# Two of the four X tiles of the first normalisation move from ScalarE to VectorE

**Profiler page.** One profiled execution on the slowest core, in us unless ns is written; L12 is line 12 of the kernel. 1 busy time (PEld: TensorE's weight loads), 2 busy tenths in 40 slices (PEclk: granted clock), 3 DMA queues, 4 the chain that ended last, 5 costly groups with the idle time before them and its releaser, 6 DMA issues.

```text
span 867.5 us, 15810 instructions
## 1 busy us (share of the span) xinstructions
PE 831.5 (96%) x6016; PEld 780.1 (90%) x6016; DVE 670.6 (77%) x1649; ACT 508.7 (59%) x1071; POOL 189.8 (22%) x156
## 2 busy tenths in 40 slices
PE   6879999999999999999999999999999999999885
PEld 6769999989899998989999898999989899998874
DVE  4865978787787878878787887878788797877654
ACT  3537457393755739375573937647393764739352
POOL 2410222221122322112232211223221122322100
PEclk9989999999999999999999999999999999999978
DMA  9052051606125150512415051151705116100001
GB/s 281 5 84 38 20 79 49 99 13 122 14 62 85 49 98 6 118 24 56 92 50 97 3 123 22 54 93 49 98 1 130 19 51 96 49 2 1 25 1 48
DMA packets 145451, 52.26 MB, mean 60 GB/s; under 512 B 118240, under 2 KB 136800, under 8 KB 145376
## 3 DMA queue, kind: packets, MB, share of 16 engines
q1 hardware_dynamic: 143520, 49.17, 28.4%
q10 hardware_dynamic: 1856, 2.10, 0.7%
HBM read 42.87 MB, written 8.39 MB: 59 GB/s over the span
## 4 chain that ended last, share of the span: by engine, by line
PE 76%; ACT 12%; POOL 6%; DVE 3%; issue 2%; DMA 1%; ACTq 0%; POOLq 0%; DVEq 0%
PE ps L1099 69%; POOL square_sum L431 5%; ACT square L602 3%; ACT expo L557 2%; PE ps L1196 2%; PE ps L1171 2%; ACT att_hi L568 2%; PE ps L1142 2%; ACT expo L562 1%; ACT hid_hi L589 1%; ACT hid L591 1%; DMA adj_sb<-in_adj_dram 1%; PE ps L1217 1%; ACT z L581 1%; ACT X_pair L517 0%
## 5 line engine op out<-in xcount | busy, mean ns | idle before, releaser
L517 ACT ACTIVATE X_pair<-resid,shift,rstd 128x256 f32<-128x256 f32 x64 | 33.2, 590 | 148.9 <-POOL shift L442 148.9
L440 POOL TENSOR_TENSOR rstd<-var_eps,minus_half 128x4 f32<-128x4 f32 x16 | 30.4, 1901 | 260.3 <-DVE var_eps L874 260.3
L1099 PE MATMUL ps<-edge_hi,incT 128*128 128x256 f32 (+1 forms) x512 | 86.3, 289 | 0.9 <-DVE edge_lo L800 0.7
L1099 PE MATMUL ps<-node_hi,inc 128*128 128x256 f32 (+1 forms) x512 | 83.8, 285 | 1.7 <-ACT node_hi L607 1.7
L1099 PE MATMUL ps<-edge_lo,incT 128*128 128x256 f32 x512 | 83.7, 284 | 0.0
L1099 PE MATMUL ps<-node_lo,inc 128*128 128x256 f32 x512 | 82.1, 283 | 0.0
L693 DVE TENSOR_TENSOR att_lo<-expo,att_hi 128x512 fp32r<-128x512 f32 x64 | 73.6, 1188 | 4.2 <-ACT att_hi L568 3.6
L1099 PEld LDWEIGHTS ps<-edge_hi,incT 128*128 128x128 f32 x512 | 71.2, 190 | 4.0 <-issue 0.9
L1099 PEld LDWEIGHTS ps<-node_hi,inc 128*128 128x128 f32 x512 | 70.8, 191 | 2.5 <-ACT node_hi L607 2.5
L1099 PEld LDWEIGHTS ps<-edge_lo,incT 128*128 128x128 f32 x512 | 71.1, 190 | 1.4 <-DVE edge_lo L808 0.2
L1099 PEld LDWEIGHTS ps<-node_lo,inc 128*128 128x128 f32 x512 | 70.7, 191 | 0.0
(11 more groups left out here) (147 smaller groups left out, 2199.5 us busy)
## 6 DMA issues: line engine op xcount, KB each, us to landing
adj_sb<-in_adj_dram SPq DMA_DIRECT2D x16, 1024.0 KB, 5.6
adj_blocks<-in_adj_dram SPq DMA_DIRECT2D x56, 256.0 KB, 7.0
x_sb<-in_x_dram SPq DMA_DIRECT2D x16, 512.0 KB, 4.8
out_dram<-out_sb SPq DMA_DIRECT2D x16, 512.0 KB, 3.2
adjT<-in_L_gnn_W_dram ACTq DMA_DIRECT2D x2, 512.0 KB, 8.0
X_pair<-in_L_gnn_Wk_dram ACTq DMA_DIRECT2D x1, 768.0 KB, 10.8
z<-in_L_gnn_Wv_dram ACTq DMA_DIRECT2D x1, 256.0 KB, 11.4
z<-in_L_gnn_aw_dram SPq DMA_DIRECT2D x1, 256.0 KB, 6.3
```

What stands on the lines that cost most here:

```text
L440: eng.tensor_tensor(rstd0[:, :], var_eps0[:, :], minus_half[:, :], ALU.pow).then_inc(rstd0_ready, 1)
L517: eng.activation(X[:, t, :], resid[:, t, :], ACT.Identity, bias=shift0[:, t:t + 1], scale=rstd0[:, t:t + 1]).then_inc(X_ready, 1)
L1099: last = eng.matmul(dst[:, 0:width], stationary, moving, start=(n == 0), stop=(n == len(terms) - 1))
```

**Starting point.**

| what | value |
|---|---|
| median of three runs | 870.34 us (869.9 to 870.75) |
| the profiled execution: its time / its span | 869.31 us / 867.5 us |
| granted clock of TensorE, mean | 0.985 |
| busy: TensorE matmul, VectorE, ScalarE, GpSimd | 96%, 77%, 59%, 22% |
| chain that ended last, by engine | PE 76%, ACT 12%, POOL 6%, DVE 3% |
| L517, X by ScalarE | x64, 33.2 us busy, 148.9 us idle before, ended by POOL shift L442 |
| L440, rstd0 by GpSimd | x16, 1901 ns each |

**Computes.**

```python
x = _layernorm(x + _L0_gnn_ref(x, adj, W1, b1, gamma, beta, W2, b2), axis=-1)   # this is X
x = _layernorm(x + _L1_gnn_ref(x, adj, Wv, bv, aw, ab, Wk, bk), axis=-1)

def _layernorm(x, axis=-1, eps=1e-05):
    m = jnp.mean(x, axis=axis, keepdims=True)
    v = jnp.var(x, axis=axis, keepdims=True)
    return (x - m) / jnp.sqrt(v + eps)
```

**Patch.** ScalarE's `normalise_X` keeps tiles 0 and 1. VectorE gets a `normalise_X` of its own for tiles 2 and 3, a `tensor_scalar` with a multiplication and an addition, called first in its body, ahead of `edges(s)`. It waits for `shift0` and for the copy of the preceding X.

```diff
             def normalise_X(r):            # ScalarE
                 eng.wait_ge(shift0_ready, r + 1)
-                for t in range(NT):
+                for t in (0, 1):
                     eng.activation(X[:, t, :], resid[:, t, :], ACT.Identity, bias=shift0[:, t:t + 1],
                                    scale=rstd0[:, t:t + 1]).then_inc(X_ready, 1)
...
+            def normalise_X(r):            # VectorE
+                eng.wait_ge(shift0_ready, r + 1)
+                wait(eng, X_copied, r)
+                for t in (2, 3):
+                    eng.tensor_scalar(X[:, t, :], resid[:, t, :], rstd0[:, t:t + 1], shift0[:, t:t + 1],
+                                      ALU.mult, ALU.add).then_inc(X_ready, 1)
...
             def body(r, last_hop, first_layer, prepare):
                 s = r + 1
+                normalise_X(r)
                 if first_layer:
                     edges(s)
```

**Forecast.** TensorE, 96% busy, was taken as the steady-state bound. Steady samples 8.4 us, last sample 1.04 and first 0.8 made 10 us at most; less a little for semaphores, the forecast was 861.0 us, range 858.5 to 865.5.

**After the run.** The edit saved 1.5% of the run time.

The median fell from 869.86 to 857.12 us (six runs each), a ratio of 0.9852 with a 95% interval of 0.9827 to 0.9876. The runs of the changed kernel lie in two groups, 854.16 to 855.92 us with a mean granted clock of 0.991 to 0.993 and 858.33 to 859.22 us with 0.985 to 0.986; the profiled execution (854.75 us, span 853.0 us, clock 0.991) belongs to the group near 855 us, and there is no trace of a run near 859 us. Repeated beside the experiments, the changed kernel had a median of 855.09 us against 868.97 (ratio 0.9844, 0.9825 to 0.9863), with three of its four runs near 855 us.

The account below looks back on a forecast made before the run.

Parts of the forecast that it names:

- the steady gain: In the steady samples, edge_hi and edge_lo start some 0.6 us sooner; 14 samples at 0.6 us give 8.4 us.
- the last sample: At the end of the kernel, the four tiles of X lie bare on the chain; the change gives 1.04 us.
- two waits: In a steady sample, X's transposes start at 470.91, not 470.64; scatter1's third group at 473.07, not 472.46; about 0.6 us.
- The price on VectorE: In each sample, VectorE needs 0.82 us for two tiles; Be comes at about 470.1, still before 470.76.
- The feared slip of edge_hi: In each sample, Be comes after 470.76 and edge_hi slips 0.15 us, giving 872.5 us; chance of slower 0.04.
- The first sample: At the start of the kernel, estimated like the last sample but somewhat less, 0.8 us.
- semaphores: Over the whole kernel, a little taken off the gain of 10 us at most.

**Why the prediction was right or wrong.**

Forecast were 861.0 us and a range of 858.5 to 865.5, measured were 857.12 us. The direction was right, and so was the size of the steady gain; the last sample was worth more than was counted, and the time came out under the range.

**The main cause: ScalarE goes on to edge_hi sooner in every sample.** `edge_hi` is the operand that ScalarE writes next, right behind X, and the product `scatter1` on TensorE needs it. The forecast took 0.6 us a sample, read as the delay of the third load group of scatter1 behind the last group ahead of the transposes of X. The traces show 2.91 us there before and 2.31 after, and 0.605 us a sample over 13 samples, 7.86 us in all. With VectorE's tiles in all samples but the last the kernel took 858.7 us beside 868.51, which is 9.8 us, the larger part of the measured gain.

**X itself was not what TensorE paid for.** The forecast named two waits, 0.27 us in front of the transposes of X and the rest in front of scatter1 by a late edge_hi, and added them. They were one behind the other on the same chain: with ScalarE kept busy for its old time by two tiles of no use, X came early and the transposes started on time, yet edge_hi was late, scatter1 had its old gaps and the kernel took 869.38 us, the time of before. An early X without an early edge_hi only moves the wait. Whether an early edge_hi would pay without an early X was not measured.

**The price on VectorE** was forecast as 0.82 us for its two tiles and a reciprocal `Be`, which edge_hi needs, that would still be in time. The pair took 0.73 us, the two instructions overlapping, and edge_hi began at Be's arrival, 0.94 us sooner against TensorE's work. The feared slip of edge_hi didn't occur.

**The first sample** was put at 0.8 us, as time in which TensorE waits for X. The size was near, the reason was not: from the start of X to the second transposes it took 53.89 us before and 53.01 after, 0.88 us, and with the early X alone, ScalarE being held, 53.92. This gain too hangs on edge_hi.

**The step that failed: "the last sample, where the four tiles lie bare on the chain, gives 1.04 us".** X itself gave 0.98 us there (1.10 us on the chain instead of 2.08), but the term left out TensorE's clock behind the idle time. In the profiled run before, the granted clock was 0.55 from the transposes of X through the z2 products, the 24 that follow on the transposed X, and this stretch took 7.65 us; in that of the changed kernel it was 1.00 and the stretch took 5.29 us, 2.36 us less. The products of the first hop ran at 0.77 in 7.46 us before and at 1.00 in 6.10 us after, 1.36 us less, which isn't shown to come from the change. With a loss of 0.08 in the rest of the tail that makes 3.64 us in this pair of runs, beside the 0.98. Whole times point the same way: the changed kernel gained 12.7 us over the kernel before, in a second series 13.9, and without VectorE's tiles in the last sample the gain was 9.8. That leaves 2.9 and 4.1 us for the last sample, where 1.04 were forecast; its tiles alone gave 1.8. A smaller term was off as well: the terms add up to 10.2 us, and the forecast took off 0.9 of them for semaphores, for which no row spoke; the steady samples gave their 0.6 us whole. Without that, and from the median of six runs (869.86 us), the sum would have been 859.6 us, and the missing 2.5 us are of the size of the clock's part.

That the idle time in front of X brings the first of these dips was tested on the kernel before: with 24 products of no use in that idle time the same stretch ran at 1.00 in 5.41 us and the kernel took 866.59 us beside 868.51. All ten of its runs had a mean clock of 0.989 or more, and none of 30 runs of the kernel before had more than 0.988. In the changed kernel filled likewise with 16 products, no run of four stood at 858 to 859 us, where four of ten stand without filler. The clock's two levels are 1.2 and 2.4 GHz; with VectorE's tiles in the last sample alone a row of the z2 products shows 0.50, which is the lower one. The Trainium skill, page "TensorE: Matmul & The Clock Gate", section "What's actually happening", has the same two levels, the lower one when idle; the rows here agree with 0.50 and 1.00.

**What stays open.** The dip in the first hop is not a consequence of the wait for X: it was there with that wait filled, in the kernel before (0.78), and absent where X came late and its dip was present (1.00 in the kernel with ScalarE held in the first fifteen samples, where the stretch behind X had 0.57). Nor does the shorter wait for X keep the clock up by itself: with VectorE's tiles in the last sample alone the kernel gained 1.8 us, the clock of the profiled run fell behind the transposes, and none of eight runs reached a mean of 0.991, which six of ten runs of the whole change did. Those two kernels waited equally long for X, 1.86 and 1.85 us. So the last sample's part is shown as 1.0 us of X plus, in the profiled runs, a clock that stays up or falls for a shorter time; what decides in a given run was not found. That the runs of the changed kernel near 859 us lost their time to these same dips is argued from their mean clocks of 0.985 to 0.987, not shown.

**What to carry to other kernels.**

When an engine's work is split with another, follow what that engine does next: here the two tiles taken from ScalarE paid because of the operand it makes behind them, and the early result alone was worth nothing. Read the stretch at the end by itself, with its granted clock: an idle time of TensorE can cost more than its length, as here, where 2.84 us of it in the kernel before were followed by a stretch of 7.65 us that took 5.41 with the idle time filled. If repeated runs fall in groups, look at their clocks before a median is explained.

**What the runs showed of the hardware.**

Adding work made a kernel faster: 24 products into a free bank in the last sample saved 1.9 us of 868.51 us, and the 8 transposes and 24 products behind them then ran at full clock. The runs of one program differed in their mean granted clock, 0.985 to 0.993, and in time with it, 859.22 to 854.16 us; and behind idle times of 1.86 and 1.85 us in two programs the clock fell in one and stayed up in the other. On a 128x256 tile in f32 the multiplication and addition took VectorE 410 ns and ScalarE 594 ns each.
